# Filter layer: the row-wise downsampling matmuls with their stationary blocks in one piece or in strips of columns

**Trace summary.** The page is one execution under the profiler, slowest core; times in us unless marked ns, Lnnn a source line. Parts: engine busy times, 40 slices in busy tenths (PEclk is TensorE's granted clock), DMA queues, the critical chain, the costliest instruction groups (busy, mean ns, idle before and its releaser), DMA issues. The chain is left out here.

```text
span 146.4 us, 4998 instructions; the slowest of 8 cores (145.4 to 146.4 us)
## 1 busy us (share of the span) xinstructions
PE 132.4 (90%) x2146; PEld 94.4 (64%) x2146; DVE 102.1 (70%) x226; ACT 74.8 (51%) x161; POOL 41.6 (28%) x50
## 2 busy tenths in 40 slices
PE   5989989999898988999998999999998999999910
PEld 5975657777687873633577577775887667668300
DVE  5777996989677598497596745574556772647963
ACT  4077888986846057423368356555201913489001
POOL 1057999776669000191000000000000000363000
PEclk9999999999999999999999999999999999999996
DMA  4799400000000000000000000000000120413202
GB/s 140 171 281 292 144 0 4 0 4 9 0 4 0 4 0 0 4 0 7 0 0 0 4 0 0 7 0 0 4 0 0 30 50 5 27 15 30 15 0 72
DMA packets 3858, 4.85 MB, mean 33 GB/s; under 512 B 1340, under 2 KB 2812, under 8 KB 3836
## 3 DMA queue, kind: packets, MB, share of 16 engines
q1 hardware_dynamic: 3836, 4.53, 12.8%
HBM read 3.75 MB, written 0.26 MB: 27 GB/s over the span
## 5 line engine op out<-in xcount | busy, mean ns | idle before, releaser
L1301 POOL TENSOR_TENSOR straight<-column,part_cols 128x512 f32<-128x512 f32 x2 | 2.6, 1282 | 61.7 <-DVE column L1363 60.3
L381 POOL TENSOR_TENSOR X<-X,mx 128x1024 f32<-128x1024 f32 (+1 forms) x10 | 15.6, 1559 | 4.5 <-DVE mx L476 4.5
L961 PE MATMUL pair<-xs,w1s 96*32 96x256 f32 (+1 forms) x216 | 15.9, 451 | 0.3 <-DVE xs L850 0.3
L961 PEld LDWEIGHTS pair<-xs,w1s 96*32 96x32 f32 x216 | 6.9, 110 | 9.2 <-issue 5.4
L1121 ACT ACTIVATE z<-pair,bias 128x138 f32<-128x138 f32 x32 | 9.4, 376 | 5.6 <-PE pair L1160 5.5
L1077 DVE COPY g<-pair 74x512 f32<-74x512 f32 x8 | 5.5, 686 | 9.3 <-PE pair L1185 9.2
L1523 PE MATMUL b<-held_yd,w 32*32 32x512 f32 x128 | 11.6, 601 | 0.0
L595 ACT ACTIVATE PT<-T 128x512 f32<-128x512 f32 x16 | 8.8, 596 | 5.3 <-PE T L683 5.3
L1184 PEld LDWEIGHTS pair<-dm,z 128*74 128x74 f32 x128 | 9.8, 147 | 2.6 <-ACT zr L1121 1.8
L171 PE MATMUL pair<-ident 128*128 128x128 f32 x86 | 11.2, 281 | 0.0
L1184 PE MATMUL pair<-dm,z 128*74 128x64 f32 x128 | 11.2, 235 | 0.0
(11 more groups left out here) (220 smaller groups left out, 317.2 us busy)
## 6 DMA issues: line engine op xcount, KB each, us to landing
w3p<-in_w3p SPq DMA_DIRECT2D x1, 544.0 KB
w3m<-in_w3m SPq DMA_DIRECT2D x1, 544.0 KB
xw<-in_xw SPq DMA_DIRECT2D x2, 256.0 KB, 3.9
x<-in_x SPq DMA_DIRECT2D x1, 512.0 KB, 6.9
masks<-in_masks SPq DMA_DIRECT2D x1, 384.0 KB, 5.7
own<-x SPq DMA_DIRECT2D x8, 32.0 KB, 2.2
own_mask<-head_sig SPq DMA_DIRECT2D x8, 32.0 KB, 3.1
out<-y SPq DMA_DIRECT2D x2, 128.0 KB, 1.9
```

The costliest lines, as they stand in the source:

```text
L381: nc.gpsimd.tensor_tensor(groups(X[j % DEEP], w), groups(X[j % DEEP], w), spread_out(mx[j % DEEP], w), ALU.subtract)\
L961: last = nc.tensor.matmul(acc[half][g][C * b:C * b + C, columns], wts[:, 3 * g + row, :], xs[:, b, rows.start + row:rows.stop + row, :].re ...
```

**Old kernel.**

- time, median of 3 runs: 148.01 us (147.81 to 148.1)
- profiled execution, span of the slowest core: 146.4 us
- spans of the 8 cores: 145.4 to 146.4 us
- granted TensorE clock, mean, by core: 0.986 to 0.991
- PE busy: 132.4 us (90%), 2146 matmul records
- PEld busy: 94.4 us (64%), 2146 weight-load records
- DVE busy: 102.1 us (70%)
- ACT busy: 74.8 us (51%)
- L1184 matmuls, pair<-dm,z, x128: 11.2 us busy, mean 235 ns
- L1184 weight loads, 128x74, x128: 9.8 us busy, mean 147 ns
- L1185 matmuls, pair<-dr,zr, x32: 4.2 us busy, mean 207 ns

**Reference program.**

```python
x = x + _L0_conv_ref(_gn(x), ...)   # windowed attention
x = x + _L1_conv_ref(_gn(x), ...)   # quantised 3x3 convolution
x = x + _L2_conv_ref(_gn(x), L2_conv_up_filter, L2_conv_down_filter, L2_conv_bias)
x = x + _L3_conv_ref(_gn(x), ...)   # deformable 3x3 convolution, group norm

def _L2_conv_ref(x, up_filter, down_filter, bias):
    # UP = DOWN = 2, 12 taps each, PAD = (11, 10, 11, 10), x is (4, 32, 64, 64)
    y = x.reshape(B * C, 1, H, W)
    y = _conv1d(y, up_filter * UP, axis=2, lhs_dil=UP, stride=1, pad=(py0, py1 + UP - 1))
    y = _conv1d(y, up_filter * UP, axis=3, lhs_dil=UP, stride=1, pad=(px0, px1 + UP - 1))
    y = y.reshape(B, C, y.shape[2], y.shape[3])
    y = y + bias[None, :, None, None]
    y = jnp.where(y >= 0, y, y * SLOPE) * jnp.float32(GAIN)
    y = y.reshape(B * C, 1, y.shape[2], y.shape[3])
    y = _conv1d(y, down_filter, axis=2, lhs_dil=1, stride=DOWN, pad=(0, 0))
    y = _conv1d(y, down_filter, axis=3, lhs_dil=1, stride=DOWN, pad=(0, 0))
    return y.reshape(B, C, y.shape[2], y.shape[3])
```

**Modification.** Each stationary block of 74 columns in `down_rows` is loaded as three strips, columns 0 to 31, 32 to 63 and 64 to 73, which go to three column groups of the array and write PSUM partitions 0 to 31, 32 to 63 and 64 to 73. The same moving operand (`dm`, or `dr` for the last matmul) is streamed once for each strip. The order of the planes, the accumulation and the waits stay. The program has 240 matmuls in `down_rows` instead of 80.

```diff
--- before.py
+++ after.py
@@ -56,6 +56,7 @@
 MAIN, REST = 128, 32
 TAIL = (UPLEN - MAIN) // 2
 HALF = W + TAPS - 2
+STRIPS = [slice(0, 32), slice(32, 64), slice(64, HALF)]
 SLOPE = 0.2
 GAIN = 2.0 ** 0.5
 
@@ -1176,14 +1177,17 @@
             pe.wait_ge(s["z_ready"], EVACUATED * (c + 1))
             after(pe, s["g_copied"], c - 1)
             for t in range(2):
-                sums = G[0:HALF, c % 2, PLANES * H * t:PLANES * H * (t + 1)]
-                at = slice(W * t, W * t + HALF)
                 for a in range(PAIRS):
                     for k in range(KINDS):
                         own = KINDS * a + k
-                        nc.tensor.matmul(sums[:, H * own:H * (own + 1)], z[c % 2][k][:, a, at], dm[:, :], start=own == 0, stop=False)
-                last = nc.tensor.matmul(sums.rearrange("p (n w) -> p n w", n=PLANES)[:, :, H - TAIL:H], zr[c % 2][:, at],
-                                        dr[:, :].rearrange("p (n w) -> p n w", n=PLANES), start=False, stop=True)
+                        for strip in STRIPS:
+                            nc.tensor.matmul(G[strip, c % 2, H * (PLANES * t + own):H * (PLANES * t + own + 1)],
+                                             z[c % 2][k][:, a, W * t + strip.start:W * t + strip.stop], dm[:, :],
+                                             start=own == 0, stop=False)
+                for strip in STRIPS:
+                    sums = G[strip, c % 2, PLANES * H * t:PLANES * H * (t + 1)].rearrange("p (n w) -> p n w", n=PLANES)
+                    last = nc.tensor.matmul(sums[:, :, H - TAIL:H], zr[c % 2][:, W * t + strip.start:W * t + strip.stop],
+                                            dr[:, :].rearrange("p (n w) -> p n w", n=PLANES), start=False, stop=True)
             last.then_inc(s["g_done"], 1)
 
         def down_columns(c):
```

**Predicted.** TensorE was taken to bound the filter stage; 1.7 us saved on 64-column passes and 0.6 us on 20-column passes made 2.3 us, cut to 2.1 us for joints, giving 145.9 us, range 145.1 to 147.6.

**Outcome.** New time over old: 0.9777, so faster.

The changed kernel takes 144.74 us (median of 4 runs, 144.61 to 144.98) against 147.91 us of the kernel before, run on the same chip: ratio 0.9777, 95% interval 0.9758 to 0.9796, so 3.2 us faster.

A forecast was written before the change was run, and what follows sets the result against it.

The forecast's parts named there:

- the joints with neighbours: Filter stage, where neighbours of down_rows need all columns: a little taken off the saving, 2.3 us to 2.1 us.
- The pace: Filter stage: TensorE busy all 2.50 us, VectorE 1.58; down_rows savings reach the end eight times, plus the tail's whole down_rows.
- What bounded the wide blocks: down_rows before: the load of the one 74-column block, not the streamed columns, sets 66 ns a pass.
- What bounds the strips: down_rows after: 64-column passes take 53 ns, as in the attention stage; 20-column passes 48 ns, bounded by three issues.
- The feared limit of issue: down_rows after: 480 blocks at 24 ns make 11.5 us against 10.6 us, kernel 149.0 us; slower had chance 0.13.
- way to the other side: The strongest case for slower: issue, with 480 small blocks replacing 160, at 24 ns each; kernel 149.0 us, slower 0.13.

**Why the forecast had the direction right and the size too small.**

**What the prediction said.** TensorE sets the pace of the eight steps; with blocks of 74 columns a pass takes 66 ns because of the load, with three strips in three column groups it takes 53 ns for 64 streamed columns and 48 ns for 20; that makes 2.3 us (2.24 before rounding), less a little for the joints with neighbours: 2.1 us faster, 145.9 us. (A pass is one of the two records of an fp32 matmul; a half of down_rows is ten of them, eight with 64 and two with 20 streamed columns.) Measured were 3.2 us, 144.74 us, below the range.

**The main cause of the gain.** A step of the filter stage went from 2.89 to 2.48 us because its 20 passes no longer wait for loads of 74 columns and no wide block stands beside a narrow one any more; eight times 0.41 us is 3.3 us. The saving has two parts. In each of the two halves of down_rows ten passes take 0.50 and 0.49 instead of 0.66 us, 0.33 us a step, 2.6 us in all. And a joint of 0.12 us a step with the following blocks of 32 columns is gone; 0.04 us of it returns in the neighbours, which leaves 0.6 us in all. Of the 3.3 us some 0.3 were given back at the end of the stage, where the last down_rows waits for ScalarE's last `zr`: from the first down_rows to the transposition behind the stage it is 22.88 us before and 19.82 after, 3.06 us less.

**The pace: right in the steps, and 0.3 us too good at the end.** TensorE was busy for the whole of the step before and after, at a granted clock of 1.00, while VectorE had 1.90 us of work in either. The 2.50 us with 1.58 us for VectorE that the prediction took for one step were a window shorter than a step, which is 2.89 us; the conclusion stands. What lengthened down_rows lengthened the kernel: 0.37 us more a step with blocks of 96 columns, 3.0 us in eight, and 3.2 us measured. That the last down_rows gains as fully as the others does not hold, since ScalarE sets its start once the work ahead of it is shorter.

**What bounded the wide blocks: right, and now shown.** With blocks of 96 instead of 74 columns and nothing else streamed, a pass went from 66 to 85 ns and the kernel took 151.18 us, 3.2 us more. Per column of the block that is 0.89 ns both times. The Trainium skill, page "TensorE: Matmul & The Clock Gate", section "LDWEIGHTS (loading the stationary operand)", gives the time of a load as its columns divided by 1.2, in ns, whatever the rows. An estimate by it is 62 ns for 74 columns and 80 ns for 96; the spacings of 66 and 85 ns in the traces lie 4 to 5 ns above it, while the record of one load of 74 columns lasts 147 ns and overlaps the next.

**What bounds the strips: right in kind for the long passes, wrong for the short ones.** Ten passes were put at 8 x 53 + 2 x 48 = 520 ns and took 0.50 and 0.49 us, which makes the passes' gain 2.6 us where 2.3 was said. By the starts of the matmuls the long passes took 56 ns, a little more than the 53, and the two short ones some 28 ns, far less than the 48, so two errors in part cancelled. The 48 ns were three issues of 16 ns, and that reason does not hold: with only the first strip left, a third of the blocks, the passes still took 56 and 28 ns, a half 0.50 us and the kernel 144.87 us. So the three column groups run side by side and two of the three are free. The same 32 columns of block take 56 ns with 64 columns streamed and 28 ns with 20, so the long passes go at the pace of their stream; 28 ns is also 32 times the 0.89 ns a column of the wide loads, which would make the load the limit of the short ones, but no run changed the width of their blocks alone.

**The feared limit of issue: not there, and misread.** The prediction's way to the other side was 24 ns for each block. Here 30 blocks come in 0.50 us, 17 ns each. The 24 ns were 84 matmuls in a stretch of 2.00 us, but that count takes in those still running when the stretch opens: 64 start inside it (its row has 66 loads), 31 ns each. Their streams of 512 columns, not issue, can be what sets that pace.

**The joint: the step that failed.** The prediction took a little off for joints, as if the strips had to pay there. In truth it was the wide blocks that paid and the strips that don't. The trace of before already showed it: the second half of down_rows had the same ten passes as the first and took 0.78 us to the next load, against 0.66. That wait was not priced. It is 0.8 us of the 1.1 us missed: 0.2 us taken off, where 0.6 us had to be added. The passes add the other 0.3. With the 0.3 us given back at the end the parts come to the 3.06 us of the traces, beside 3.2 us between the medians, whose interval reaches from 3.0 to 3.6.

**That it is the change of width, by experiments.** With only the last matmul of each half put back as a whole block, a step has four changes between 74 and 32 columns, and the kernel took 149.35 us, 1.4 us slower than the one before that has no strips at all; counting passes alone, four a step at 66 instead of 28 ns, would have given 145.9. With only that last matmul in strips and the rest whole, it took 149.23 us, where the passes alone promised 146.8. In the first of these a half lasts 0.81 us for 0.58 us of passes, in the second 0.85 us for 0.59, so two changes, one each way, cost 0.23 and 0.26 us: 0.12 or 0.13 us a change. Within a half the last matmul follows the others in every kernel, with the same operands and the same PSUM bank, and costs nothing extra where all ten passes are whole (0.66 us) or all are in strips (0.50 us), so what is left is the width. Not every change of width counts: blocks of 32 and of 10 columns alternate in the strips and cost no more than blocks of 32 alone. Last, in the kernel before, a block for the unused columns 96 to 127 put right behind the wide ones still loaded 0.78 us after the half's first load, and the kernel stayed at 148.67 us beside 148.65: the small block waits although nothing holds the cells that it needs. The Trainium skill, page "TensorEngine Tiling (Array Packing)", section "Key Properties", states that changing the tiling mode, not just the tile, drains TensorE. The traces agree that such a change costs time, 0.11 to 0.13 us here; that 74 columns and 32 run in different modes, and that the wait is a drain, no run here shows.

**Left open.** The 0.04 us by which the neighbours grew lie at their start: before, down_columns' matmuls of 256 columns start with the neighbours' first load (94.81), after, 0.05 us behind it (92.69 against 92.64), and from there to up_columns it is 0.55 and 0.54 us; why they start later was not tried. Blocks of 74 and 96 columns beside blocks of 32 are the only widths tried, so where the border lies is open. The two other changes of a step, up_rows into down_rows and the neighbours into up_columns, kept their waits of 0.36 and 0.41 us; how much of these is the change of shape and how much the draining of their own streams was not tried.

**What to carry to other kernels.**

Price a chain of short matmuls by the larger of a block's load, per column of the block, and its stream, per moving column; here 0.89 ns and, by 56 ns for 64 columns, 0.87 ns. Where the load is larger, as with 74 columns of block and 64 streamed, strips of up to 32 columns in separate column groups can load and stream side by side; here 30 blocks in 0.50 us, one every 17 ns, showed no cost in issue. Cut all blocks of such a chain or none, and look at the width that the neighbours have: here every change between 74 and 32 columns cost about 0.12 us, so cutting four fifths of the passes made the kernel 1.4 us slower and cutting all made it 3.2 us faster. Then look at the end of the stage, where another engine may set the start of the last piece: here it took back 0.3 us. To find such joints, compare two equal stretches that differ only in what follows them, from first load to next load.

**What the runs showed of the hardware that was not expected.**

- A change between blocks of 74 and of 32 columns, both over 128 rows, costs 0.11 to 0.13 us, as the mean of one change each way, and a block for a column group that the wide one does not use waits as well (0.78 us after the half's first load, where ten passes take 0.66).
- Three strips cost what one does: a half took 0.50 us with 30 blocks and with 10, and the kernels took 144.74 and 144.87 us. The passes took 56 ns with 64 streamed columns and 28 ns with 20 in both.
- The loads of wide blocks came at the same spacing with 64 and with 20 columns streamed: 66 ns at 74 columns of block, 85 ns at 96.
